# Second attention of a two-block kernel: exponentials by head from PSUM, one power for two layer norms, another order on GpSimd

### What is the reference?

```python
def _layernorm(x, axis=-1, eps=1e-05):
    m = jnp.mean(x, axis=axis, keepdims=True)
    v = jnp.var(x, axis=axis, keepdims=True)
    return (x - m) / jnp.sqrt(v + eps)

# the second cross attention, query = _layernorm(x), key = value = ctx_1024 [4, 77, 256]
q = _split_heads(query @ Wq)            # 16 heads of 64
k = _split_heads(key @ Wk)
v = _split_heads(value @ Wv)
scores = jnp.einsum('bhqd,bhkd->bhqk', q, k) / jnp.sqrt(64)
scores = scores + mask
attn = jax.nn.softmax(scores, axis=-1)
ctx = jnp.einsum('bhqk,bhkd->bhqd', attn, v)
x = x + ctx.transpose(0, 2, 1, 3).reshape(B, -1, 16 * 64) @ Wo
# the FFN behind it takes _layernorm(x), scaled by the largest absolute value of all of it
```

### What was edited?

The heads are grouped 5, 5, 6 instead of 6, 5, 5. The exponentials of the first five are taken by ScalarE, one head at a time, straight from PSUM, with the negated and scaled maximum as bias and the head's sum from the accumulator; the other eleven keep VectorE's shift and sum. PROB_SCALE is multiplied onto the reciprocals by GpSimd, instead of 1/PROB_SCALE onto the sums by VectorE. The variances of the two layer norms stand side by side (`ve34`), and one power serves both. GpSimd scales probabilities first, then makes the low half of the first ten heads, then the power and shifts, then the low half of the last six. ScalarE's normalise and high half of x come at the end of the step; the low half of x moves to VectorE, a step later, and so does its transpose. The largest absolute value is taken a step later, and one step is added at the end (`LAST3 = NT + 4`). The conditions of `step3` are now written `is_tile(...)`.

```diff
-    HG = [(0, 6), (6, 5), (11, 5)]
+    HG = [(0, 5), (5, 5), (10, 6)]
...
     def transpose_x():
-        sp.wait_ge(n["x16_ready"], s + 3)
-        wait(sp, n["scores3_done"], 3 * (s + 1))
-        sp.dma_start_transpose(xT3[s % 2][:, :, :], x16.rearrange("p l c -> p (l c)"))\
-            .then_inc(landed("xT3_ready", s + 2)[0], 16)
+        sp.wait_ge(n["x16_ready"], s + 2)
+        wait(sp, n["scores3_done"], 3 * s)
+        sp.dma_start_transpose(xT3[(s + 1) % 2][:, :, :], x16.rearrange("p l c -> p (l c)"))\
+            .then_inc(landed("xT3_ready", s + 1)[0], 16)
+    if is_tile(s + 1):
+        transpose_x()
+    if is_tile(i):
         transpose_high()
-    if ln3:
-        transpose_x()
-    if probs:
         transpose_low()
...
     def scale_probs(e):
         h0, nh = HALVES[e]
-        pool.wait_ge(n["rec3_ready"], i + 1)
         part = es[i % 2][:, h0 * L:(h0 + nh) * L].rearrange("p (h k) -> p h k", h=nh)
-        nc.gpsimd.tensor_tensor(part, part, rec3[:, h0:h0 + nh].unsqueeze(2).to_broadcast([P, nh, L]),
+        nc.gpsimd.tensor_tensor(part, part, rec3s[:, h0:h0 + nh].unsqueeze(2).to_broadcast([P, nh, L]),
                                 ALU.mult).then_inc(n["probs3_ready"], 1)
     def low(e):
...
-    if ln3:
-        pool.wait_ge(n["ln3_var_eps"], s + 3)
-        wait(pool, n["xn3_ready"], s + 2)
-        nc.gpsimd.tensor_tensor(rs3, ve3, neghalf, ALU.pow).then_inc(n["ln3_rstd"], 1)
-        pool.wait_ge(n["ln3_rstd"], s + 3)
-        nc.gpsimd.tensor_scalar(nm3, mv3[:, 0:1], rs3, -1.0, ALU.mult, ALU.mult).then_inc(n["ln3_shift"], 1)
-    if probs:
+    if is_tile(i):
+        pool.wait_ge(n["rec3_ready"], i + 1)
+        nc.gpsimd.tensor_scalar(rec3s, rec3, PROB_SCALE, None, ALU.mult).then_inc(n["rec3_scaled"], 1)
+        pool.wait_ge(n["rec3_scaled"], i + 1)
         scale_probs(0)
         scale_probs(1)
-    if tail:
-        pool.wait_ge(n["ln4_var_eps"], j + 1)
-        wait(pool, n["xn4_ready"], j)
-        nc.gpsimd.tensor_tensor(rs4, ve4, neghalf, ALU.pow).then_inc(n["ln4_rstd"], 1)
-        pool.wait_ge(n["ln4_rstd"], j + 1)
-        nc.gpsimd.tensor_scalar(nm4, mv4[:, 0:1], rs4, -1.0, ALU.mult, ALU.mult).then_inc(n["ln4_shift"], 1)
-    if probs:
         low(0)
+    ln = slice(0 if is_tile(s + 2) else 1, 2 if is_tile(j) else 1)
+    if ln.start < ln.stop:
+        if is_tile(s + 2):
+            pool.wait_ge(n["ln3_var_eps"], s + 3)
+        wait(pool, n["xn3_ready"], min(s + 2, NT))
+        if is_tile(j):
+            pool.wait_ge(n["ln4_var_eps"], j + 1)
+            wait(pool, n["xn4_ready"], j)
+        nc.gpsimd.tensor_tensor(rs34[:, ln], ve34[:, ln], neghalf.to_broadcast([P, ln.stop - ln.start]), ALU.pow)\
+            .then_inc(n["rstd34_ready"], 1)
+        pool.wait_ge(n["rstd34_ready"], s + 3)
+        if is_tile(s + 2):
+            nc.gpsimd.tensor_scalar(nm3, mv3[:, 0:1], rs34[:, 0:1], -1.0, ALU.mult, ALU.mult)\
+                .then_inc(n["ln3_shift"], 1)
+        if is_tile(j):
+            nc.gpsimd.tensor_scalar(nm4, mv4[:, 0:1], rs34[:, 1:2], -1.0, ALU.mult, ALU.mult)\
+                .then_inc(n["ln4_shift"], 1)
+    if is_tile(i):
         low(1)
-    if ln3:
-        pool.wait_ge(n["x16_high"], s + 3)
-        nc.gpsimd.tensor_tensor(x16[:, 1, :], xn3, x16[:, 0, :], ALU.subtract).then_inc(n["x16_ready"], 1)
...
+    def exps_by_head():
+        act.wait_ge(n["max3_scaled"], s + 1)
+        wait(act, n["rec3_ready"], s)
+        if s >= 2:
+            act.wait_ge(n["P16_ready"], 2 * (s - 2) + 1)
+        for h in range(HG[0][1]):
+            last = nc.scalar.activation(es[s % 2][:, h * L:(h + 1) * L], banks[3 * (s % 2)][:, h * L:(h + 1) * L],
+                                        ACT.Exp, scale=unscale[:, 0:1], bias=nmu[:, h:h + 1],
+                                        accum_out=sum3[:, h:h + 1])
+        last.then_inc(n["exp3_heads"], 1)
     def exps(q):
         h0, nh = HG[q]
-        act.wait_ge(n["scores3_shifted"], 3 * s + q + 1)
+        act.wait_ge(n["scores3_shifted"], 2 * s + q)
...
-    if ln3:
+    if is_tile(i):
+        high(0)
+    if is_tile(s):
+        exps_by_head()
+    if is_tile(i):
+        high(1)
+    if is_tile(s):
+        exps(1)
+        exps(2)
+    if is_tile(s + 2):
         act.wait_ge(n["ln3_shift"], s + 3)
         wait(act, n["x16_ready"], s + 2)
-        nc.scalar.activation(xn3, tile(s + 2), ACT.Identity, scale=rs3, bias=nm3).then_inc(n["xn3_ready"], 1)
+        nc.scalar.activation(xn3, tile(s + 2), ACT.Identity, scale=rs34[:, 0:1], bias=nm3)\
+            .then_inc(n["xn3_ready"], 1)
         act.wait_ge(n["xn3_ready"], s + 3)
-        if s >= -1:
+        if is_tile(s + 1):
             act.wait_ge(*landed("xT3_ready", s + 1))
         nc.scalar.activation(x16[:, 0, :], xn3, ACT.Copy).then_inc(n["x16_high"], 1)
-    if soft:
-        exps(0)
-    if probs:
-        high(0)
-    if soft:
-        exps(1)
-    if probs:
-        high(1)
-    if tail:
+    if is_tile(j):
         act.wait_ge(n["ln4_shift"], j + 1)
         if j == LATE:
             for k in range(3):
                 act.wait_ge(n0[f"w_transposed_{k}"], 16)
-        nc.scalar.activation(xn4[:, j, :], tile(j), ACT.Identity, scale=rs4, bias=nm4).then_inc(n["xn4_ready"], 1)
-    if soft:
-        exps(2)
+        nc.scalar.activation(xn4[:, j, :], tile(j), ACT.Identity, scale=rs34[:, 1:2], bias=nm4)\
+            .then_inc(n["xn4_ready"], 1)
...
     def largest(q):
         h0, nh = HG[q]
         dve.wait_ge(n["scores3_done"], 3 * s + q + 1)
-        v.tensor_reduce(mx3[:, h0:h0 + nh], banks[3 * (s % 2) + q][:, 0:nh * L]
-                        .rearrange("p (h k) -> p h k", h=nh), AX.X, ALU.max).then_inc(n["max3_ready"], 1)
+        if q == 0:
+            wait(dve, n["max3_scaled"], s)
+        v.tensor_reduce(mx3[:, h0:h0 + nh] if q else nmx, banks[3 * (s % 2) + q][:, 0:nh * L]
+                        .rearrange("p (h k) -> p h k", h=nh), AX.X, ALU.max, negate=q == 0)\
+            .then_inc(n["max3_ready"], 1)
+    def scale_largest():
+        dve.wait_ge(n["max3_ready"], 3 * s + 1)
+        wait(dve, n["exp3_heads"], s)
+        v.tensor_scalar(nmu, nmx, unscale[:, 0:1], None, ALU.mult).then_inc(n["max3_scaled"], 1)
     def shift(q):
         h0, nh = HG[q]
         if s >= 2:
-            dve.wait_ge(n["P16_ready"], 2 * (s - 2) + (q + 2) // 2)
+            dve.wait_ge(n["P16_ready"], 2 * (s - 2) + q)
         dve.wait_ge(n["max3_ready"], 3 * s + q + 1)
...
     def sums(q):
         h0, nh = HG[q]
-        dve.wait_ge(n["exp3_done"], 3 * s + q + 1)
     def reciprocals():
-        dve.wait_ge(n["sum3_ready"], 3 * s + 3)
-        v.tensor_scalar(sum3s, sum3, 1.0 / PROB_SCALE, None, ALU.mult).then_inc(n["sum3_scaled"], 1)
-        wait(dve, n["probs3_ready"], 2 * s)
-        dve.wait_ge(n["sum3_scaled"], s + 1)
-        v.reciprocal(rec3, sum3s).then_inc(n["rec3_ready"], 1)
+        dve.wait_ge(n["sum3_ready"], 2 * s + 2)
+        dve.wait_ge(n["exp3_heads"], s + 1)
+        wait(dve, n["rec3_scaled"], s)
+        v.reciprocal(rec3, sum3).then_inc(n["rec3_ready"], 1)
+    if is_tile(s + 2):
         stats(n, "ln3", s + 2, st3)
-    if tail:
+    if is_tile(s + 1):
+        dve.wait_ge(n["x16_high"], s + 2)
+        v.tensor_tensor(x16[:, 1, :], xn3, x16[:, 0, :], ALU.subtract).then_inc(n["x16_ready"], 1)
+    if is_tile(j):
         dve.wait_ge(n["attn3_out"], j + 1)
         v.scalar_tensor_tensor(tile(j), banks[6 + j % 2][:, 0:D], unscale[:, 1:2], tile(j), ALU.mult, ALU.add)\
             .then_inc(n["x_after_attn3"], 1)
-    if ln3:
+    if is_tile(s + 2):
         wait(dve, n["ln3_shift"], s + 2)
         moments(n, "ln3", s + 2, st3, mv3)
-    if soft:
+    if is_tile(s):
         largest(0)
-    if ln3:
+    if is_tile(s + 2):
         dve.wait_ge(n["ln3_moments"], s + 3)
-        v.tensor_scalar(ve3, mv3[:, 1:2], EPS, XN_SCALE ** -2, ALU.add, ALU.mult).then_inc(n["ln3_var_eps"], 1)
-    if soft:
-        shift(0)
-    if tail:
+        wait(dve, n["rstd34_ready"], s + 2)
+        v.tensor_scalar(ve34[:, 0:1], mv3[:, 1:2], EPS, XN_SCALE ** -2, ALU.add, ALU.mult)\
+            .then_inc(n["ln3_var_eps"], 1)
+    if is_tile(s):
+        scale_largest()
+    if is_tile(j):
         dve.wait_ge(n["x_after_attn3"], j + 1)
         apart(dve)
         stats(n, "ln4", j, st4)
-    if soft:
+    if is_tile(s):
         largest(1)
-    if tail:
+    if is_tile(j):
         wait(dve, n["ln4_shift"], j)
         moments(n, "ln4", j, st4, mv4)
-    if soft:
+    if is_tile(s):
         shift(1)
-    if tail:
+    if is_tile(j):
         dve.wait_ge(n["ln4_moments"], j + 1)
-        wait(dve, n["ln4_rstd"], j)
-        v.tensor_scalar(ve4, mv4[:, 1:2], EPS, None, ALU.add).then_inc(n["ln4_var_eps"], 1)
-    if soft:
+        wait(dve, n["rstd34_ready"], s + 2)
+        v.tensor_scalar(ve34[:, 1:2], mv4[:, 1:2], EPS, None, ALU.add).then_inc(n["ln4_var_eps"], 1)
+    if is_tile(s):
         largest(2)
-        sums(0)
         shift(2)
         sums(1)
```

(35 more changed lines are left out.)

### What does the profiler show before the change?

One profiled execution on the slowest core, in us unless ns is written; L12 is line 12 of the kernel. 1 busy time (PEld: TensorE's weight loads), 2 busy tenths in 40 slices (PEclk: granted clock), 3 DMA queues, 4 the chain that ended last, 5 costly groups with the idle time before them and its releaser, 6 DMA issues. The chain is left out here.

```text
span 703.1 us, 11970 instructions
## 1 busy us (share of the span) xinstructions
PE 558.7 (79%) x3492; PEld 401.9 (57%) x3492; DVE 535.5 (76%) x1486; ACT 315.4 (45%) x664; POOL 378.2 (54%) x547
## 2 busy tenths in 40 slices
PE   3774999999999999578866888888888885688476
PEld 2554887787777787435544555555555553223154
DVE  3476688787888887378887888878888884598656
ACT  1221433434344343334655545545454452478693
POOL 2012434434343444357777887878877885256431
PEclk9855999999999999889999999999999999799889
DMA  8900000000000000424456664454554543323098
GB/s 282 328 1 0 2 1 1 0 0 0 0 0 0 0 2 2 131 41 83 88 119 113 139 111 90 90 90 92 91 80 97 88 91 75 72 71 84 0 325 274
DMA packets 134471, 55.44 MB, mean 79 GB/s; under 512 B 117214, under 2 KB 130069, under 8 KB 134421
## 3 DMA queue, kind: packets, MB, share of 16 engines
q1 hardware_dynamic: 129573, 45.36, 30.0%
q0 software_dynamic: 3744, 9.31, 3.9%
q10 hardware_dynamic: 1104, 0.17, 0.1%
HBM read 12.88 MB, written 4.19 MB: 24 GB/s over the span
## 5 line engine op out<-in xcount | busy, mean ns | idle before, releaser
L1340 PE MATMUL bank<-arena,work 128*128 128x256 f16 (+2 forms) x1536 | 232.4, 302 | 67.9 <-DMA work<-work 65.7
L1340 PEld LDWEIGHTS bank<-arena,work 128*128 128x128 f16 x1536 | 148.9, 99 | 137.9 <-DMA work<-work 58.6
L1340 PE MATMUL bank<-work 128*128 128x256 f32 (+5 forms) x704 | 138.7, 342 | 12.4 <-POOL work L583 9.4
L560 POOL TENSOR_TENSOR small<-small 128x1 f32<-128x1 f32 x64 | 35.2, 549 | 159.0 <-DVE small L1023 159.0
L1340 PEld LDWEIGHTS bank<-work 128*128 128x128 f32 (+1 forms) x704 | 102.2, 201 | 29.9 <-issue 9.8
L625 POOL TENSOR_TENSOR work<-work 128x847 f16<-128x847 f32 x64 | 85.4, 1357 | 6.5 <-ACT work L799 6.5
L616 POOL TENSOR_TENSOR work<-work,small 128x847 f32<-128x847 f32 x64 | 76.5, 1216 | 0.9 <-DVE small L1195 0.9
L804 ACT ACTIVATE work<-x_sb,small 128x256 f32<-128x256 f32 x32 | 19.2, 600 | 126.7 <-POOL small L633 126.7
L1186 DVE TENSOR_REDUCE small<-work 128x5 f32<-128x385 f32 (+1 forms) x96 | 55.7, 580 | 22.2 <-ACT work L791 19.6
L791 ACT ACTIVATE work<-work,small 128x385 f32<-128x385 f32 (+1 forms) x96 | 59.7, 623 | 8.3 <-DVE work L1178 8.3
L1169 DVE TENSOR_REDUCE small<-bank 128x5 f32<-128x385 f32 (+1 forms) x96 | 54.4, 566 | 6.3 <-PE bank L1340 6.3
(11 more groups left out here) (161 smaller groups left out, 1001.5 us busy)
## 6 DMA issues: line engine op xcount, KB each, us to landing
work<-work POOLq DMA_DIRECT2D x16, 384.0 KB, 4.3
x_sb<-in_x SPq DMA_DIRECT2D x4, 1024.0 KB, 12.1
out_x<-x_sb SPq DMA_DIRECT2D x8, 512.0 KB, 4.1
work<-work POOLq DMA_DIRECT2D x7, 256.0 KB, 2.4
work<-work SPq DMA_TRANSPOSE x104, 3.4
xn<-xn POOLq DMA_DIRECT2D x3, 384.0 KB, 2.8
arena<-in_L_xattn_Wk SPq DMA_DIRECT2D x1, 1024.0 KB, 9.6
arena<-in_L_xattn_Wq SPq DMA_DIRECT2D x1, 1024.0 KB, 11.3
```

Of the source, the lines that this page charges most:

```text
L560: nc.gpsimd.tensor_tensor(rs, ve, neghalf, ALU.pow).then_inc(n[tag + "_rstd"], 1)
L1340: return nc.tensor.matmul(o_, l, r, start=start, stop=stop)
```

### How long did it take before?

| | before |
|---|---|
| median of 3 runs | 702.28 us (700.88 to 708.75) |
| profiled execution: own time, span | 705.01 us, 703.1 us |
| busy, share of span: PE, DVE, POOL, ACT | 79%, 76%, 54%, 45% |
| 400 to 640 us of the span, busy us of 240: PE, DVE, POOL, ACT | 188.8, 194.4, 175.8, 121.7 |
| granted TensorE clock, 400 to 640 us | 0.97 |
| largest wait of ScalarE, 410 to 610 us: L804 for GpSimd's L633 | 74.0 us in 18 waits |

### Faster or slower?

The edit saved 5.6% of the run time.

| | before | changed |
|---|---|---|
| median | 703.08 us (4 runs, 700.88 to 708.75) | 665.03 us (4 runs, 663.29 to 665.32) |
| ratio to before | | 0.9442 (95%: 0.9383 to 0.9501) |
| profiled execution: own time, span | 705.01, 703.1 us | 663.29, 661.4 us |
| regular tile, reciprocal to reciprocal (profiled execution, as all below) | 8.56 us | 7.52 us |
| first to last reciprocal (31 tiles) | 275.9 us | 239.7 us |

The kernel is 38 us faster by the medians. In the two profiled executions 36.2 us lie between the first and the last reciprocal of the second attention: 31 x 1.04 = 32.2 from the regular tile and 4.0 from the tiles that are longer or shorter than it. The rest lies outside of that stretch and is no larger than what executions of equal code differ by: the kernel before took 700.88 to 708.75 us.

The account below looks back on a forecast made before the run. A loop through VectorE, GpSimd and ScalarE bounds the second attention, no full engine: 8.56 us a tile falls to 7.7, gaining 27 us over 32 tiles, less some 4: 702 - 23, near 680. Expected 681 us, 668 to 697 in 8 of 10 cases.

Parts of the forecast that it names:

- the new order: Second attention: normalise and high half of x leave the loop; gain 0.85 us a tile, 27 us over 32 tiles.
- a new loop of 7.7 us: Second attention, reciprocal to reciprocal: GpSimd's scaling and probabilities, ScalarE's high halves, heads and exponentials, VectorE's end, 0.2 us hops.
- VectorE's own work: VectorE per tile of the second attention: about 7.3 us after the change, so it does not set the pace.
- a wait of ScalarE for VectorE's scaled maxima: In the new loop, before the five heads: a short wait, 0.3 us.
- The five heads: ScalarE in the new loop: five heads at 0.36 us each, start to start with the accumulator read, 1.8 us.
- The other terms: New loop: scaling 0.3, probabilities 1.5, high halves 0.8 and 0.5, two exponentials 1.1, VectorE's end 1.2, hops 0.2 us.
- gave back 4 us: Whole stage: some 4 us lost, as three integer-weight steps have less ScalarE idle time, and one drain step is added.
- VectorE's relief: VectorE per tile: loses one shift and one sum of scores, about 0.6 us each, and the 0.72 us scaling.
- 0.72 us of VectorE as saved: VectorE per tile: the scaling of the sums is removed, 0.72 us; a tiny scaling is added.
- The road to slower: New loop: reads don't overlap, heads cost 2.7 us, VectorE waits behind GpSimd; loop 8.8 us, kernel 710 us; slower 0.13.

### Why was the prediction right in direction and wrong in size?

- **Main cause.** The forecast put the gain in the new order, and so do the runs: ScalarE's normalise and high half of x no longer stand between VectorE's variance and the exponentials (ScalarE waited 4.17 us a tile for GpSimd's layer norm shift before them), and the ring runs from reciprocal over probabilities and exponentials to reciprocal. With that order but without the exponentials by head the kernel took 651.9 us and a tile 6.94; with those exponentials alone, in the old order, 734.8 us and 9.82; before it was 701 to 703 us and 8.56, and with both 665.0 us and 7.52. The order is worth 49 us without the heads and 70 with them. The order has the low half of x on VectorE, the scaling's new place and the single power in it. The scaling's place is a necessary part: with PROB_SCALE multiplied onto the sums by VectorE again, and all else of the change kept, the kernel took 710.3 us. The moves on GpSimd and on ScalarE were not tried one without the other.
- **What bounds.** The forecast had a loop through VectorE, GpSimd and ScalarE, not a full engine, and a new loop of 7.7 us. The profile shows that loop at 7.52 us. VectorE's own work was put at 7.3 us a tile, though the forecast's own figures (8, less two of 0.6 and 0.72, plus 0.4) give 6.5; it was busy 6.3 of 7.52 us, and TensorE, put at 7.1, about that. Neither set the pace in the changed kernel. Without the exponentials by head TensorE did, at 6.94 us a tile, busy without a gap.
- **Terms inside it.** 0.3 us were set aside for a wait of ScalarE for VectorE's scaled maxima of the scores. In regular tiles it did not come (the maxima are done at 438.24 us, ScalarE's high half of the probabilities starts at 438.25); in the three tiles with integer weights it came with 1.8 to 1.9 us each. The five heads took 1.96 us instead of 1.8. The other terms held within 0.2 together. The regular tile brought 32 us where 27 were forecast, 5 us more.
- **The step that failed.** The forecast gave back 4 us, for the steps in which integer weights are made and for one more drain step, and had no term for late transposes of x. Measured, what stands above regular tiles fell from 10.6 to 6.6 us, a gain of 4.0: an error of 8 us, the largest. What it did name cost 3.9 us, near its 4 partly by luck: 0.7 in the three tiles with weights, where VectorE's late maxima, and not only ScalarE's work, held the ring, and 3.2 at the ends of the pipeline; the extra drain step does not show (121.1 us from the last reciprocal to the end before, 120.1 after). What it left out brought 7.8 us: five long tiles of the old loop (5.0 us) are gone, and the tiles between and behind the weight steps stand 2.8 us less above regular ones. In the old loop ScalarE waited 8 times, 12.1 us, until a transpose of x had left its buffer, and in one long tile the scores came late from TensorE at a granted clock of 0.50; in the new order one wait of 0.8 us is left, and the granted clock is 1.00 over all tiles behind those with weights. A second buffer for x's pair, alone in the kernel before, gave 3.7 us of it (697.4); the rest was not shown by a run of its own. The other 5 us are the regular tile's, 2 lie outside of the stage, and the rest of the distance from 681 to 665 us is rounding.
- **The exponentials by head.** The forecast priced them in the loop, yet counted VectorE's relief among what the change brings. VectorE was not the limit with them (busy 6.3 of 7.52 us), and they cost 13 us: 1.96 us of ScalarE in the ring where one exponential of 385 columns takes 0.5 from start to start. Of these 1.46 us a tile only 0.58 come back without them, as TensorE's 6.94 us then set the pace.
- **The scaling of the sums.** The forecast read 0.72 us of VectorE as saved when the scaling by PROB_SCALE goes to GpSimd. Moved alone in the kernel before it gave nothing (700.7 us), since the wait for x's buffer took its place. Put back alone in the changed kernel it costs 45 us (710.3 us, 9.42 us a tile), and not by its own 0.18 us: GpSimd's scaling of 0.26 us had held GpSimd's long multiplication back until VectorE's low half of x had started. Without it the low half started 0.12 us behind the multiplication and took 1.63 us instead of 0.40, and the scaled maxima behind it took 1.49.
- **The road to slower.** The forecast named VectorE's small operations and x's low half waiting behind GpSimd's, with accumulator reads that don't overlap, for 710 us. In regular tiles of the change the waiting did not lengthen the ring, but one instruction of 0.26 us kept it off: the kernel with the scaling put back on VectorE took 710.3 us by that way; that the two times agree is luck, as the forecast's needed the reads too. Those reads overlap: the read of 0.19 us costs 0.09 of the 0.39 us from head to head.
- The Trainium skill, "SBUF — State Buffer", section "SBUF: two separate sides", says that VectorE and GpSimd share a pair of ports as an exclusive lock held for a whole instruction, for VectorE's operations in a two-port mode, or with two SBUF inputs when GpSimd's operation reads SBUF. The traces agree: 1.63 us against 0.40 for the subtraction of two SBUF operands, by which of the two starts first.
- The single power for two layer norms was worth nothing: with two of them the kernel took 664.5 us, as GpSimd idled 0.78 us a tile.

### What carries over to other kernels?

Where every engine waits once a tile, write down the ring of last waits and take out what need not stand in it; relieving the busiest engine by lengthening another that is in the ring costs time, as the heads did. Try each part of a bundle alone, and each taken out of the whole: here the best kernel was the change without one of its parts, and another part was worth nothing alone but 45 us in the whole. A late transfer can cost twice, by the wait and, where TensorE idles for it, by the slower clock behind it. When VectorE and GpSimd both work from SBUF, look at which starts first before moving even a 0.2 us instruction.

### What was not expected of the hardware?

- Behind an idle of 2.56 us TensorE's granted clock fell to 0.50, and sixteen matmuls took 3.68 us instead of 2.44.
- The same VectorE subtraction, 128x256 from SBUF, took 0.40 us when it started 0.23 us before GpSimd's multiplication and 1.63 us when it started 0.12 us after; five columns of tensor_scalar took 0.23 us where GpSimd started later, 1.49 us behind a running subtraction of GpSimd. A tensor_scalar of one column took 0.14 us even in the middle of GpSimd's multiplication (at 446.76 us in the kernel before).
- Taking 0.26 us of work from GpSimd and adding 0.18 us to VectorE lengthened a tile by 1.9 us.
- An exponential of 77 columns from PSUM with its accumulator read costs 0.39 us from start to start, of which the read is 0.09.
